# Eleven groups of layer-norm roots by Newton's steps on DVE in place of ACT's square root; six of eight score biases copied by ACT in place of four; the routing's first steps and its Exp in another order

## The chip, the cores and the metric

One core of one Trainium2 chip. The metric is the device time of one execution in microseconds, here the median of three runs. Engines: PE (matrix products), DVE, ACT and POOL (elementwise), SP (issues DMAs).

## The reference

A gated block of cross attention and a mixture of experts, in float32, for 32 sequences of 128 tokens and width 256:

```
x = x + tanh(g0) * xattn(layernorm(x), ctx, mask, bias)      # 16 heads of 16, softmax over 128 keys, q, k, v, o projections with biases
x = x + tanh(g1) * ffn(layernorm(x))                        # 2 shared experts + the best 2 of 8 routed ones, hidden width 512, silu(x w1) * (x w3) w2
layernorm(x) = (x - mean) / sqrt(var + 1e-5)                 # over the 256 features, no scale or shift
router: logits = x rw + eb; the two largest of 8; softmax over the two
```

Both layer norms need one reciprocal root per token: 32 columns of 128 partitions each.

## The kernel before

Tokens of a sequence lie on the 128 partitions. The 32 sequences are worked in 16 pairs, i = 0 to 15. Each engine has its own list of instructions written out by hand, and semaphores tie them. High and low float16 or bfloat16 parts stand for float32 operands of PE, so most products are three matmuls.

**A pair** has eight steps n = 0 to 7 (two sequences times four groups of four heads). In step n PE does the transposed scores of this pair (`scores_t(i, n)`, into one of two banks that ACT has set to the bias with `set_bias`), the values of two steps before, and the plain scores of the next step of the row maxima (`scores(i + 1, ...)`), into one bank, psS. DVE reduces each of these plain scores to row maxima (`maxima`) before PE may write the bank again; four reduces are followed by a clamp, a transpose on PE, and a row that travels by DMA into the stacked queries. ACT takes the exponential of the transposed scores, POOL subtracts its high part (`prob_low`, line 724, 128x512). Between these stand the projections of pair i+2 (keys in step 1, queries in step 3, values in step 7), the output projection of pair i-1, the router of pair i-3, and, from pair 4 on, four units of a shared expert ("fill": PE up, ACT tanh in `fill_gate` line 992, DVE two products in `fill_hidden`, POOL the low part, line 732, PE down). POOL adds the output bias (line 720) in step 4.

**The bias of the plain scores** comes from PE, as a product of an identity with the bias (line 1243, 512 columns), or, for every odd step from pair 5 on (`copied_bias`), from ACT, which copies it into psS (`set_score_bias`, line 946) once `mx_ready` says that the reduce before is done; PE then waits for `score_bias_set`.

**The roots.** A group is 2, 4 or 8 columns: three groups ahead of the loop, then x's groups 4, 5 and 8 (pairs 1, 3, 7) and x1's groups of two pairs (four columns) in pairs 3, 5, ..., 15, and the last one behind the loop. DVE takes mean and variance (`ln_variances`, `var_eps`), ACT the square root (`take_roots`, line 968), which needs a table other than that of Exp and Tanh, DVE the reciprocal and the product with the mean (`ln_scales`, lines 1727 and 1728). `normalise` and `write_row` (ACT and DVE) wait for `ln_ready`. Pairs 3 and 7 have two groups each. In DVE's list `ln_scales` stands between the reduces of steps 2 and 3, in pair 1 behind the query remainders. `ln_link` lets DVE wait for its own last instruction.

**The hand-over.** Behind the loop come the last fill units 48 to 55, the last router rows, and then 9 shared tiles of four units u, 32 routed tiles and 7 half tiles. In a unit PE computes two up products (`up`), ACT the silu, DVE `hidden` and `hidden_low`, PE `down`. Ahead of the first `hidden` DVE does the routing on all 4096 tokens: `best_expert` twice, the sum of the one-hots (PICK_STEP, 14 steps), a difference (EXP_STEP), and `fill_add`. ACT takes Exp of that difference ahead of the first silu; PE counts ranks with 33 matmuls (`ranks`, lines 1551 and 1553) behind `up` of unit 1. `gate_values` (u = 0) needs the Exp, `tile_counts` (u = 1) the ranks.

Of the kernel before, what the change touches and what calls it, by code (L numbers as in the profile page):

```python
# [6 lines left out]
ALU = mybir.AluOpType  # L7
# [25 lines left out]
LATE = NCHUNK - SHARED_CHUNKS  # L33
EPS = 1e-5
RW = D + 4
CLEAR = 10
# [5 lines left out]
FILL = 7  # L42
# [14 lines left out]
def build(nc, x, ctxT, bias_q, bias_t, mask, g_att, g_ffn, attw, qkb, vb, ob,  # L57
          rw, eb, wall, out):
    es = ExitStack()
    with es:  # L60
# [357 lines left out]

        COPIED_FROM = 5

        def copied_bias(n):
            return n >= 8 * COPIED_FROM and n % 2

# [430 lines left out]
        def _(act):  # L854
# [176 lines left out]
            for i in range(NPAIR):  # L1031
                fill, j, r = fill_units(i), i + AHEAD, i - NROW
                if j - 1 < NPAIR:
                    values_high(j - 1)
                exponential(i, 0)
                if i == 3:
                    take_roots(5, 16, 8)
                if i == 7:
                    take_roots(8, 24, 8)
                if i % 2 and i >= 3:  # L1040
                    take_roots(row_group(i - 3), 2 * (i - 3), 4)
                if j < NPAIR:
                    xn_high(j)
                if fill:
                    fill_gate(fill[0])
                exponential(i, 1)
                max_row(i, 1)
                if COPIED_FROM <= i + 1 < NPAIR:
                    set_score_bias(i + 1, 1)
                if j < NPAIR:  # L1050
                    keys_high(j)
                exponential(i, 2)
                if j + 1 < NPAIR and i != 1:
                    normalise(j + 1)
                if fill:
                    fill_gate(fill[1])
                exponential(i, 3)
                if PIECES_IN[i]:
                    piece_high(PIECES_IN[i][0])
                if i:  # L1060
                    out_high(i - 1, bank_out(i - 1))
                if COPIED_FROM <= i + 1 < NPAIR:
                    set_score_bias(i + 1, 3)
                if j < NPAIR:
                    queries_high(j)
                if i == 1:
                    take_roots(4, 8, 8)
                exponential(i, 4)
                if r >= 0:
                    write_row(r)  # L1070
                if fill:
                    fill_gate(fill[2])
                exponential(i, 5)
                if i + 1 < NPAIR:
                    max_row(i + 1, 0)
                if len(PIECES_IN[i]) > 1:
                    piece_high(PIECES_IN[i][1])
                if COPIED_FROM <= i + 1 < NPAIR:
                    set_score_bias(i + 1, 5)
                if j + 1 < NPAIR:  # L1080
                    context_high(j + 1)
                exponential(i, 6)
                if i == 1:
                    normalise(j + 1)
                if r >= 0:
                    rows_high(r, psT)
                if fill:
                    fill_gate(fill[3])
                exponential(i, 7)
                if COPIED_FROM <= i + 1 < NPAIR:  # L1090
                    set_score_bias(i + 1, 7)
# [9 lines left out]
            fill_gate(u + 3)  # L1101
            take_roots(row_group(14), 28, 4)
            write_row(14)
# [20 lines left out]

            act.wait_ge(route, EXP_STEP)
            A.activation(sm[:, 5, :], sm[:, 4, :], ACT.Exp).then_inc(exp_ready, 1)
            def copy_y(t, p, k):
# [17 lines left out]
            def body(r, p, sect, prev, nxt, k):  # L1145
                for u, j, last in steps(r, sect):
# [3 lines left out]
                    else:  # L1150
                        act.wait_ge(hid_ready, u - 1)
                    A.activation(sil[j % 2], pb[2 + 2 * (j % 2)][:, :], ACT.Silu).then_inc(sil_ready, 1)  # L1152
                    if sect == "1":
                        if u in SEND_AT:
                            send_high(SEND_AT[u])
                        for _ in range(HIGHS_AFTER[u]):
                            piece_high(high_at[0])
                            high_at[0] += 1
# [13 lines left out]
        def _(pe):  # L1172
# [57 lines left out]
            def scores(i, b, k):  # L1230
# [9 lines left out]
                if copied_bias(8 * i + n):  # L1240
                    pe.wait_ge(score_bias_set, (8 * (i - COPIED_FROM) + n) // 2 + 1)
                else:
                    mm(bank[:, :], ident16[:, :], bq_f[:, bass.ts(k, 512)], start=True, stop=False, skip_group_check=True)
# [400 lines left out]
            def body(r, p, sect, prev, nxt, k):  # L1644
# [10 lines left out]
                for u, j, last in steps(r, sect):  # L1655
# [25 lines left out]
                    if known(u) and u == 0:  # L1681
                        fill_down_of(8 * FILL - 1)
                    if known(u) and u == 1:
                        ranks()
# [19 lines left out]
        def _(dve):  # L1704
# [19 lines left out]
            def ln_scales(n, at, count):  # L1724
                a = slice(at, at + count)
                dve.wait_ge(ln_std, n)
                ln_link(V.reciprocal(rstd[:, a], std[:, a]))
                V.scalar_tensor_tensor(out=nmr[:, a], in0=mean[:, a], scalar=-1.0, in1=rstd[:, a],
                                       op0=ALU.mult, op1=ALU.mult).then_inc(ln_ready, 1)
# [170 lines left out]
            for i in range(NPAIR):  # L1900
# [29 lines left out]
                if i >= 6 and i % 2 == 0:  # L1930
                    fill_add((i - 6) // 2)

                if more:
                    maxima(i + 1, 0, 2)
                late_stats(i, 3)
                if fill:
                    fill_hidden(fill[1])
                if i == 3:
                    ln_scales(5, 16, 8)
                if i == 7:  # L1940
                    ln_scales(8, 24, 8)
                if i % 2 and i >= 3:
                    ln_scales(row_group(i - 3), 2 * (i - 3), 4)

# [7 lines left out]
                if i == 1:  # L1952
                    ln_scales(4, 8, 8)
                late_stats(i, 4)
# [51 lines left out]
            dve.wait_ge(stats_done, 2 * B)  # L2006
            ln_variances(28, 4, 1.0)
            fill_hidden(u + 3)
            ln_scales(row_group(14), 28, 4)
            write_row(14)  # L2010
# [36 lines left out]

            best_expert(0, lg)
            link(V.scalar_tensor_tensor(out=other, in0=hots[0], scalar=-3.0e38, in1=lg, op0=ALU.mult, op1=ALU.add))
            best_expert(1, other)  # L2050
            assert link(V.tensor_tensor(pick[:, 0:B, :], hots[0], hots[1], ALU.add)) == PICK_STEP
            assert link(V.tensor_tensor(sm[:, 4], sm[:, 2], sm[:, 0], ALU.subtract)) == EXP_STEP
            fill_add(FILL - 1)

            def hidden(u, q):
# [8 lines left out]
            def hidden_low(u, q):  # L2064
                if known(u) and u >= UH:
                    dve.wait_ge(ht_set, u - UH + 1)
                else:
                    dve.wait_ge(hid_ready, u + 1)
                V.tensor_tensor(hlo[q], hid[q], words_high(hid[q]), ALU.subtract).then_inc(hlo_ready, 1)  # L2069


# [112 lines left out]
            def body(r, p, sect, prev, nxt, k):  # L2184
                for u, j, last in steps(r, sect):
                    hidden(u, j % 2)
                    if sect != "H":
                        hidden_low(u, j % 2)
# [7 lines left out]
                    if sect == "1":  # L2196
                        if u == 0:
                            gate_values()
                        elif u == 1:
                            tile_counts()  # L2200
# [69 lines left out]
```

## Time and profile before

| | |
|---|---|
| three runs | 864.68, 868.66, 870.66 us, median 868.66 |
| the profiled execution | 862.14 us, its span 860.4 us |
| granted PE clock, mean | 0.988 of full speed |
| attention stage (pairs) | to about 400 us |
| shared tiles from | about 412 us |
| ACT table loads | 21, 1.28 us each |

Times in rows are us from the span's start. PE's busy time is modelled: a row's end lies behind the slot after which the next matmul can start. What stands in square brackets is the idle time of that engine just before the row and what ended it.

### The profile page before, as it was taken

The numbers are of one execution on the slowest core, as the hardware profiler recorded it, in microseconds if no ns is written. First come the engines' busy times: TensorE is split into PE (matmuls) and PEld (weight loads), VectorE is DVE, ScalarE is ACT, GpSimd is POOL, SyncE is SP. The second block draws the span as 40 slices with busy tenths as digits, with TensorE's granted clock in tenths as the row PEclk, the third lists the DMA queues.
The fourth block names the chain that finished last, engine by engine and source line by source line (L and its number), as shares of the span: only waits on it lengthen the run. The fifth ranks groups of instructions, "written<-read, shape, count | busy, mean of one in ns | idle before, by whom it ended". The sixth has DMA issues, their size and how long they took to land.

```text
span 860.4 us, 23654 instructions
## 1 busy us (share of the span) xinstructions
PE 793.2 (92%) x8705; PEld 688.8 (80%) x8706; DVE 532.7 (62%) x1193; ACT 453.8 (53%) x856; POOL 421.1 (49%) x441
## 2 busy tenths in 40 slices
PE   5787888999999999988899999999999999999992
PEld 4566677888888888887788888888888888888761
DVE  6687878877877777766787667634343433434330
ACT  5688988788888888774144443222222222222231
POOL 6365554656655556562047877023433443344322
PEclk9999999999999999999999999999999999999997
DMA  7754363454534443223046988435545544554432
GB/s 216 192 144 123 79 160 98 109 125 113 120 85 98 117 106 99 46 74 120 6 134 221 306 291 287 119 61 77 70 66 72 71 65 62 74 70 62 58 46 24
DMA packets 114965, 96.09 MB, mean 112 GB/s; under 512 B 59296, under 2 KB 105344, under 8 KB 114880
## 3 DMA queue, kind: packets, MB, share of 16 engines
q1 hardware_dynamic: 97168, 64.05, 31.4%
q0 software_dynamic: 16096, 28.75, 15.9%
q10 hardware_dynamic: 1616, 2.13, 0.8%
q8 instruction: 57, 0.93, 0.5%
q14 instruction: 28, 0.23, 0.1%
HBM read 33.72 MB, written 38.96 MB: 84 GB/s over the span
## 4 chain that ended last, share of the span: by engine, by line
PE 72%; DVE 11%; ACT 6%; issue 5%; DMA 3%; POOL 1%; ACTq 0%; SPq 0%; DVEq 0%; POOLq 0%
PE bank L1571 10%; PE bank L1569 10%; PE bank L1570 10%; PE bank L1618 5%; PE bank L1621 5%; PE bank L1620 5%; PE bank L1193 4%; PE bank L1245 2%; DVE arena L1761 2%; PE bank L1385 2%; PE bank L1387 2%; PE bank L1386 2%; DMA out<-arena 2%; PE bank L1270 2%; PE bank L1227 1%
## 5 line engine op out<-in xcount | busy, mean ns | idle before, releaser
L1569 PE MATMUL bank<-arena 128*128 128x256 f16 x800 | 218.1, 273 | 0.0
L1571 PE MATMUL bank<-arena 128*128 128x256 f16 x800 | 218.1, 273 | 0.0
L1570 PE MATMUL bank<-arena 128*128 128x256 f16 x800 | 218.1, 273 | 0.0
L847 POOL DMA_INDIRECT out<-arena x71 | 110.6, 1558 | 204.4 <-ACT arena L1136 184.2
L2062 DVE TENSOR_TENSOR arena<-arena,bank 128x512 f32<-128x512 f32 x107 | 73.5, 687 | 202.1 <-PE bank L1571 179.9
L724 POOL TENSOR_TENSOR arena<-arena 128x512 f16<-128x512 f32 x128 | 135.6, 1062 | 98.8 <-ACT arena L952 98.1
L1152 ACT ACTIVATE arena<-bank 128x512 f32<-128x512 f32 x107 | 63.8, 597 | 207.5 <-PE bank L1571 198.4
L1761 DVE TENSOR_REDUCE arena<-bank 128x4 f32<-128x512 f32 x128 | 87.6, 686 | 58.1 <-PE bank L1245 57.1
L1618 PE MATMUL bank<-arena 128*128 (+1 forms) x400 | 109.1, 273 | 2.1 <-DVE arena L2069 2.1
L1621 PE MATMUL bank<-arena 128*128 (+1 forms) x400 | 109.0, 273 | 0.0
L1620 PE MATMUL bank<-arena 128*128 (+1 forms) x400 | 109.0, 273 | 0.0
L1571 PEld LDWEIGHTS bank<-arena 128*128 (+1 forms) x800 | 78.3, 98 | 9.1
L1570 PEld LDWEIGHTS bank<-arena 128*128 (+1 forms) x800 | 78.3, 98 | 9.0
L1569 PEld LDWEIGHTS bank<-arena 128*128 (+1 forms) x800 | 78.3, 98 | 9.0
L952 ACT ACTIVATE arena<-bank 128x512 f32<-128x512 f32 x128 | 75.2, 588 | 14.6 <-PE bank L1270 14.5
L835 POOL DMA_INDIRECT xslots<-arena x64 | 70.4, 1100 | 19.4 <-issue 14.6
L942 ACT ACTIVATE bank<-arena 128x512 f32<-128x512 f32 x128 | 76.9, 602 | 4.7 <-ACT arena L932 0.7
L2069 DVE TENSOR_TENSOR arena<-arena 128x512 f16<-128x512 f32 x107 | 74.0, 692 | 4.2 <-ACT arena L1143 0.8
L1136 ACT ACTIVATE arena<-bank,arena 128x256 f32<-128x256 f32 x71 | 30.2, 471 | 77.2 <-PE bank L1621 69.4
L732 POOL TENSOR_TENSOR arena<-arena 128x256 f16<-128x256 f32 x56 | 34.4, 615 | 60.7 <-DVE arena L1827 60.7
L1385 PE MATMUL bank<-arena 128*128 128x256 f16 x224 | 61.5, 275 | 1.6 <-DVE arena L1827 1.6
L1386 PE MATMUL bank<-arena 128*128 128x256 f16 x224 | 61.4, 274 | 0.0
(211 smaller groups left out, 1874.5 us busy)
## 6 DMA issues: line engine op xcount, KB each, us to landing
arena<-arena SPq DMA_DIRECT2D x96, 128.0 KB, 3.8
xslots<-pad_row POOLq DMA_DIRECT2D x10, 1040.0 KB, 5.3
stage<-wall SPq DMA_DIRECT2D x20, 512.0 KB, 5.2
arena<-wall SPq DMA_DIRECT2D x10, 512.0 KB, 6.3
arena<-ctxT SPq DMA_DIRECT2D x16, 256.0 KB, 3.6
xrows<-arena SPq DMA_DIRECT2D x16, 256.0 KB, 3.1
arena<-xrows SPq DMA_DIRECT2D x16, 256.0 KB, 4.9
out<-xs SPq DMA_DIRECT2D x16, 256.0 KB, 5.2
```

The lines of the kernel that those rows point to most:

```text
L724: G.tensor_tensor(flat(prob_lo[n % 4]), flat(prob[n % 4]), words_high(flat(prob[n % 4])), ALU.subtract).then_inc(prob_lo_ready, 1)
L847: G.indirect_dma_start(out, bass.IndirectOffsetOnAxis(ap=tile_id[:, t, w:w + 1], axis=0), ysb[p][:, w, :], None, compute_op=ALU.add).then_ ...
L942: A.activation(psX[n % 2][:, :], bt_f[:, bass.ts(n % NQ, 512)], ACT.Copy).then_inc(bias_set, 1)
L1385: mm(o, hi, a_h[:, c, :], start=(c == 0), stop=False)
L1386: mm(o, hi, a_l[:, c, :], start=False, stop=False)
L1569: mm(o, hi, xh[1 + p][:, c, :], start=(c == 0), stop=False)
L1570: mm(o, hi, xl[1 + p][:, c, :], start=False, stop=False)
L1571: last = mm(o, lo, xh[1 + p][:, c, :], start=False, stop=(c == C - 1))
L1618: mm(o, hi[:, rows_of], w_hi, start=(first and t == 0 and m == 0), stop=False, skip_group_check=True)
L1620: mm(o, hi[:, rows_of], w_lo, start=False, stop=False, skip_group_check=True)
L1621: last = mm(o, hlo[q][:, rows_of], w_hi, start=False, stop=(last_unit and m == 1), skip_group_check=True)
L1761: V.tensor_reduce(mx[:, b, bass.ts(k, QUAD)], bank_s(8 * i + 4 * b + k)[:, :].rearrange("p (h t) -> p h t", h=QUAD), AX.X, ALU.max).then_i ...
```

## The change

1. Groups of roots from pair 1 on are computed on DVE alone. `ln_start` makes a first guess from the bits of the variance (shift right by one, subtract from a constant) and one Newton step; `ln_finish` two more steps and the product with the mean. `ln_start` stands between the reduces of steps 1 and 2 (in pair 1 between those of steps 2 and 3), `ln_finish` where `ln_scales` stood. Behind the loop both stand ahead of `fill_hidden` of unit 51, where `ln_scales` stood behind it. ACT's `take_roots` is kept for the three groups ahead of the loop.
2. From the sixth pair on ACT copies the score biases of steps 1, 2, 3, 5, 6 and 7 (before: 1, 3, 5, 7).
3. `hidden` and `hidden_low` of unit 0 go between the two arg-maxes on DVE; ACT's Exp goes behind the silu of unit 1; PE's `ranks` behind `up` of unit 2; `gate_values` to unit 1.

```diff
-            return n >= 8 * COPIED_FROM and n % 2
+            return n >= 8 * COPIED_FROM and n % 8 in COPIED          # COPIED = (1, 2, 3, 5, 6, 7)
 ACT, in the loop
                 exponential(i, 0)
-                if i == 3:
-                    take_roots(5, 16, 8)
-                if i == 7:
-                    take_roots(8, 24, 8)
-                if i % 2 and i >= 3:
-                    take_roots(row_group(i - 3), 2 * (i - 3), 4)
...
                 exponential(i, 2)
+                if COPIED_FROM <= i + 1 < NPAIR:
+                    set_score_bias(i + 1, 2)
                 if j + 1 < NPAIR and i != 1:
                     normalise(j + 1)
...
                 exponential(i, 6)
+                if COPIED_FROM <= i + 1 < NPAIR:
+                    set_score_bias(i + 1, 6)
...
 ACT, at the hand-over
-            act.wait_ge(route, EXP_STEP)
-            A.activation(sm[:, 5, :], sm[:, 4, :], ACT.Exp).then_inc(exp_ready, 1)
...
                     A.activation(sil[j % 2], pb[2 + 2 * (j % 2)][:, :], ACT.Silu).then_inc(sil_ready, 1)
+                    if known(u) and u == 1:
+                        act.wait_ge(route, EXP_STEP)
+                        A.activation(sm[:, 5, :], sm[:, 4, :], ACT.Exp).then_inc(exp_ready, 1)
 PE
-                    if known(u) and u == 1:
+                    if known(u) and u == 2:
                         ranks()
 DVE
+            def ln_start(n, at, count):
+                a = slice(at, at + count)
+                v, y = var_eps[:, a].bitcast(I32), std[:, a].bitcast(I32)
+                dve.wait_ge(ln_var, n)
+                ln_link(V.tensor_scalar(y, v, 1, None, ALU.logical_shift_right))
+                ln_link(V.tensor_scalar(y, y, -1.0, float(ROOT_START), ALU.mult, ALU.add))
+                ln_newton(at, count, std)
+
+            def ln_newton(at, count, to):
+                a = slice(at, at + count)
+                v, y, d = var_eps[:, a], std[:, a], moments[:, a, 1]
+                ln_link(V.scalar_tensor_tensor(out=d, in0=y, scalar=-0.5, in1=y, op0=ALU.mult, op1=ALU.mult))
+                ln_link(V.tensor_tensor(d, d, v, ALU.mult))
+                ln_link(V.scalar_tensor_tensor(out=to[:, a], in0=d, scalar=1.5, in1=y, op0=ALU.add, op1=ALU.mult))
+
+            def ln_finish(at, count):
+                a = slice(at, at + count)
+                ln_newton(at, count, std)
+                ln_newton(at, count, rstd)
+                V.scalar_tensor_tensor(out=nmr[:, a], in0=mean[:, a], scalar=-1.0, in1=rstd[:, a],
+                                       op0=ALU.mult, op1=ALU.mult).then_inc(ln_ready, 1)
...
+                if i == 3:
+                    ln_start(5, 16, 8)
+                if i == 7:
+                    ln_start(8, 24, 8)
+                if i % 2 and i >= 3:
+                    ln_start(row_group(i - 3), 2 * (i - 3), 4)
 
                 if more:
                     maxima(i + 1, 0, 2)
                 late_stats(i, 3)
                 if fill:
                     fill_hidden(fill[1])
...
-                    ln_scales(row_group(i - 3), 2 * (i - 3), 4)
+                    ln_finish(2 * (i - 3), 4)
 
                 if more:
                     maxima(i + 1, 0, 3)
...
             best_expert(0, lg)
+            hidden(0, 0)
+            hidden_low(0, 0)
```

## Rows read from the trace of the kernel before

**Rows 1.** The page, its first part: busy us (share of the span) and instructions of each engine.
```profile
PE 793.2 (92%) x8705; PEld 688.8 (80%) x8706; DVE 532.7 (62%) x1193; ACT 453.8 (53%) x856; POOL 421.1 (49%) x441
```

**Rows 2.** Windows, pairs 9, 10: length; PE, PEld, DVE, ACT, POOL busy; clock, DMA.
```profile
237.52:261.60 24.08, 22.71 (x314) 20.06 (x313) 18.69 (x41) 20.60 (x43) 13.96 (x16) 1.00 0.38 101
261.60:284.38 22.78, 22.44 (x315) 19.98 (x313) 17.93 (x43) 19.00 (x38) 13.99 (x16) 1.00 0.47 119
```

**Rows 3.** Timelines of ACT and PE, pair 9: start, us, engine, line, operation.
```profile
240.45 0.57 ACT L946 ACTIVATE bank<-arena 128x512 f32<-128x512 f16 x1
...
241.17 0.38 PE L1245 MATMUL bank<-arena 127*128 127x128 f16 x4 [0.93 <-ACT bank L946]
```

**Rows 4.** Groups by line, ACT: count | busy us, mean ns | idle before.
```profile
L968 ACT ACT_TABLE_LOAD x9 | 11.5, 1283 | 0.2
...
L992 ACT ACT_TABLE_LOAD x7 | 9.0, 1283 | 0.1
```

**Rows 5.** Timeline of PE, stalls behind a root: pairs 1 and 15, last root.
```profile
66.94 0.40 PE L1270 MATMUL bank<-arena 128*128 128x128 f16 x4 [2.02 <-ACT bank L942]
...
377.07 0.28 PE L1385 MATMUL bank<-arena 128*128 128x256 f16 x1 [1.59 <-DVE arena L1827]
...
405.77 0.28 PE L1404 MATMUL bank<-arena 128*128 128x256 f16 x1 [1.74 <-POOL arena L732]
```

**Rows 6.** Timeline of PE, end of pair 3.
```profile
113.47 0.20 PE L1358 MATMUL bank<-rwh,arena 128*128 128x8 f16 x2 [2.05 <-DVE arena L1810]
```

**Rows 7.** Timelines of DVE, PE and ACT at the hand-over.
```profile
413.14 0.41 DVE L2041 TENSOR_REDUCE arena<-arena 128x32 f32<-128x256 f32 x1
...
419.26 0.29 PE L1551 MATMUL bank<-arena 128*128 128x264 f16 x1 [0.81 <-DVE arena L2051]
...
423.22 0.28 PE L1618 MATMUL bank<-arena 128*128 128x256 f16 x1 [1.79 <-DVE arena L2069]
...
419.52 0.23 ACT L1126 ACTIVATE arena<-arena 128x32 f32<-128x32 f32 x1 [7.20 <-DVE arena L2052]
```

**Rows 8.** Windows, between pairs 4 and 5.
```profile
139.40:142.60 3.20, 3.20 (x32) 2.76 (x31) 2.03 (x5) 2.67 (x5) 1.41 (x2) 0.51 0.22 70
```

**Rows 9.** Timelines of PE and ACT, pair 10, third and fourth scores.
```profile
266.32 0.39 PE L1245 MATMUL bank<-arena 127*128 127x128 f16 x4
...
269.48 0.38 PE L1245 MATMUL bank<-arena 127*128 127x128 f16 x4
...
265.60 1.08 ACT L893 ACTIVATE arena<-xs,nmr,rstd 128x256 f32<-128x256 f32 x2
...
268.48 0.59 ACT L946 ACTIVATE bank<-arena 128x512 f32<-128x512 f16 x1
```

**Rows 10.** Timelines of DVE and POOL: small DVE operations, pairs 3, 7, 9.
```profile
101.94 0.16 DVE L1728 SCALAR_TENSOR_TENSOR nmr<-moments,rstd 128x4 f32<-128x4 f32 x1
...
199.05 0.44 DVE L1728 SCALAR_TENSOR_TENSOR nmr<-moments,rstd 128x4 f32<-128x4 f32 x1
...
198.86 0.61 POOL L732 TENSOR_TENSOR arena<-arena 128x256 f16<-128x256 f32 x1
...
247.76 0.98 DVE L1768 TENSOR_SCALAR arena<-arena 128x16 f32<-128x16 f32 x1
...
244.73 1.04 POOL L724 TENSOR_TENSOR arena<-arena 128x512 f16<-128x512 f32 x1 [1.35 <-ACT arena L952]
...
247.67 1.04 POOL L724 TENSOR_TENSOR arena<-arena 128x512 f16<-128x512 f32 x1
```

**Rows 11.** Timeline of DVE, reduces and scalings, pairs 9 and 3.
```profile
243.87 0.69 DVE L1761 TENSOR_REDUCE arena<-bank 128x4 f32<-128x512 f32 x1 [0.81 <-PE bank L1245]
...
245.26 0.17 DVE L1727 RECIPROCAL rstd<-std 128x4 f32<-128x4 f32 x1
...
247.03 0.69 DVE L1761 TENSOR_REDUCE arena<-bank 128x4 f32<-128x512 f32 x1 [1.24 <-PE bank L1245]
...
103.21 0.69 DVE L1761 TENSOR_REDUCE arena<-bank 128x4 f32<-128x512 f32 x1 [1.10 <-PE bank L1245]
```

More of the change, by code:

```diff
@@ L34 @@
 EPS = 1e-5
+ROOT_START = 0x5F3759DF
 RW = D + 4
@@ L415, in bank_s @@
             return psC if n < 7 and n % 2 else psS
-        COPIED_FROM = 5
+        COPIED_FROM, COPIED = 5, (1, 2, 3, 5, 6, 7)
         def copied_bias(n):
-            return n >= 8 * COPIED_FROM and n % 2
+            return n >= 8 * COPIED_FROM and n % 8 in COPIED
         def fill_units(i):
@@ L1101, in _ @@
             fill_gate(u + 3)
-            take_roots(row_group(14), 28, 4)
             write_row(14)
@@ L1240, in scores @@
                 if copied_bias(8 * i + n):
-                    pe.wait_ge(score_bias_set, (8 * (i - COPIED_FROM) + n) // 2 + 1)
+                    pe.wait_ge(score_bias_set, len(COPIED) * (i - COPIED_FROM) + COPIED.index(n) + 1)
                 else:
@@ L1937, in _ @@
                     fill_hidden(fill[1])
+                if i == 1:
+                    ln_start(4, 8, 8)
                 if i == 3:
-                    ln_scales(5, 16, 8)
+                    ln_finish(16, 8)
                 if i == 7:
-                    ln_scales(8, 24, 8)
+                    ln_finish(24, 8)
                 if i % 2 and i >= 3:
-                    ln_scales(row_group(i - 3), 2 * (i - 3), 4)
+                    ln_finish(2 * (i - 3), 4)
                 if more:
@@ L1952, in _ @@
                 if i == 1:
-                    ln_scales(4, 8, 8)
+                    ln_finish(8, 8)
                 late_stats(i, 4)
@@ L2007, in _ @@
             ln_variances(28, 4, 1.0)
+            ln_start(row_group(14), 28, 4)
+            ln_finish(28, 4)
             fill_hidden(u + 3)
-            ln_scales(row_group(14), 28, 4)
             write_row(14)
@@ L2046, in best_expert @@
                 link(V.tensor_tensor(hot, ie, over_e(sel), ALU.is_equal))
[L2048 to L2053, printed above, removed]
             def hidden(u, q):
@@ L2069, in hidden_low @@
                 V.tensor_tensor(hlo[q], hid[q], words_high(hid[q]), ALU.subtract).then_inc(hlo_ready, 1)
+            best_expert(0, lg)
+            hidden(0, 0)
+            hidden_low(0, 0)
+            link(V.scalar_tensor_tensor(out=other, in0=hots[0], scalar=-3.0e38, in1=lg, op0=ALU.mult, op1=ALU.add))
+            best_expert(1, other)
+            assert link(V.tensor_tensor(pick[:, 0:B, :], hots[0], hots[1], ALU.add)) == PICK_STEP
+            assert link(V.tensor_tensor(sm[:, 4], sm[:, 2], sm[:, 0], ALU.subtract)) == EXP_STEP
+            fill_add(FILL - 1)
             thr, base, shift = cnt[:, 8], cnt[:, 9], cnt[:, 10]
@@ L2185, in body @@
                 for u, j, last in steps(r, sect):
-                    hidden(u, j % 2)
-                    if sect != "H":
+                    if not known(u) or u:
+                        hidden(u, j % 2)
+                    if sect != "H" and (not known(u) or u):
                         hidden_low(u, j % 2)
@@ L2196, in body @@
                     if sect == "1":
-                        if u == 0:
+                        if u == 1:
                             gate_values()
-                        elif u == 1:
                             tile_counts()
```

2 lines of the change are left out of this document (removed).

## The prediction

> **What bounds the kernel now.** I read the page's engine table first: PE is busy 92% of the 860.4 us, the next engine, DVE, 62% [rows 1]. So time is won where PE stands still, or from its own instructions. Nearly all edits lie in the attention stage (to about 400 us) and at its hand-over to the shared and routed work. I therefore cut the attention stage into pairs, from one key projection to the next [rows 2]: a pair with an even index takes 22.78 us (pair 10 is shown; 8 and 12 are alike), one with an odd index 24.08 (pair 9; 7, 11 and 13 are within 0.1 of it). The reader should see that the odd pair's 1.30 us goes with 1.6 us more of ACT, not with PE, whose count is the same.
>
> In pair 9 ACT's score-bias copy, behind two table loads, ends at 241.02, and PE waits for it 0.93 us [rows 3]. (The modelled end of a PE row lies some 0.16 us behind its slot, so this stall is nearer 1.1.) The groups by line count 9 loads of 1.28 us ahead of roots and 7 ahead of the tanh that follows one [rows 4]; the two others stand ahead of an exponential, in pairs 1 and 3. That makes 18 loads, 23.1 us of ACT, that come and go with the moved roots. The timeline of PE names the other stalls behind a root: 2.02 us in pair 1, 1.59 in pair 15, 1.74 by the last root [rows 5]. Pair 3 is another matter: its large wait, 2.05, is for a DVE subtraction [rows 6]. At the hand-over PE waits 0.81 and 1.79 us, while ACT waits 7.20 for the routing difference ahead of its first gate [rows 7].
>
> **The change part by part.** *Table loads (gain).* Pairs 7, 9, 11, 13 fall to an even pair's time: 4 x 1.3 = 5.2. Pair 1 gives its 2.0, pair 15 1.6, the last root 1.7. Pair 5 gives nothing: its loads fall where PE itself runs slowly, at a granted clock of 0.51 from 139.4 to 142.6 [rows 8]. Pair 3 gives nothing, DVE is its bound. Sum 10.5.
>
> *Hand-over (gain).* Gate 0 no longer waits for the routing, and the rank matmuls come one unit later. DVE starts its routing at 413.14 and PE got the ranks' input at 419.2, 14 steps later [rows 7]; the first arg-max is six of them, so it ends near 415.5. Hidden 0 and its remainder, two passes of 0.7, end by 417, and PE wants them at 418.3, where its wait of 0.81 began. Both stalls go: 0.8+1.8 = 2.6. What would be late next is unit 1's remainder, which DVE reaches some 9.4 us after 413.1, at 422.5, against PE's want near 424, after two more sets of matmuls and the ranks; so nothing. The Exp now stands between two gates and needs a table load before and behind it: 2.6 us of ACT, with little else to do in these units, so 0, and up to 2.6 if that cover were gone. The queues of SP and POOL keep their order, and no row of the hand-over names a DMA: 0.
>
> *Score biases (nothing).* Two more of eight copies per pair from the sixth on, 22 in all: 13 us of ACT, and 22 x 0.21 = 4.7 us less of PE (512 columns at the 2.4 GHz that [rows 2] show as granted). The seventh copy should fit: 0.2 gained. The third does not. ACT is dense there: a copy put in at 265.60, ahead of the normalising, ends at 266.2, and PE starts on it 0.15 later, which is when it starts these scores now, 266.32 [rows 9]. All behind it on ACT (normalising, a gate, an exponential, the output copy) moves by 0.54, so the copy of 268.48 ends at 269.6, where PE wanted it at 269.48: 0.3 lost. Together 0 per pair; from -0.43 (both matmuls saved) to +0.3.
>
> *Newton's steps on DVE (cost).* Eleven groups move. Each had a reciprocal and one scaling; each now has 12 linked operations, five in a first part, seven in a second, none reading PSUM. The scaling shows the price: 0.16 us where POOL is idle, some 0.20 from start to start. Beside POOL the same instruction takes 0.44 us and ends at 199.49, where POOL's subtraction, which had begun ahead of it at 198.86, ended at 199.47; the clamp of 16 columns takes 0.98 and ends at 248.74, POOL's at 248.71 [rows 10]. All ten such cases that I looked at end so. POOL's next operation is queued and starts at once, so where POOL runs without a gap it lets one DVE operation through per operation of its own. In pair 9 it runs so from 244.73 to 248.71, and the second part starts at 245.26 [rows 10, 11]: five of its seven operations end at about 245.8, 246.4, 247.0, 247.7 and 248.7, the other two by 249.1. The reduce of the fourth scores, at 247.03 before, starts 2.1 late. The first part's 1.0 us has 0.81 idle [rows 11]. The clamp behind the reduce had itself waited 0.8 for POOL and may not now, so I take 1.8 late (1.3 to 2.1), and since DVE's list is full from there until the heads are normalised, and PE waits for that, PE loses the same. ACT's row copy waits for the same result, and behind it stand the sixth exponential and its successors, which are late by no more than PE is.
>
> The Trainium skill ("SBUF — State Buffer", section "SBUF: two separate sides") states a rule that speaks against this change: DVE and GpSimd share one port pair as "an exclusive lock", held for the whole instruction, also against a DVE operation with two SBUF inputs. By it all the steps wait, as I sum them; without it the sum would be that of the first rival.
>
> Pairs 5, 9, 11, 13: 4 x 1.8 = 7.2. Pair 7 has two groups: 19 operations at 0.2 = 3.8, five that wait for POOL, 3.3, less the four old ones, 0.9, less the idle 0.81+1.24 of rows 11: 4.1. Pair 3, also two: 24 x 0.2 = 4.8, waits of 2.5, less 0.7 for the old, less the idle 1.10 [rows 11]: 5.5, all passed on, since PE ends that pair waiting for DVE [rows 6]. Pair 1: 2.0 more, of which part fits: 1.3. Pair 15 has no reduces left: 0.6. Last group: 11 operations, now ahead of the hidden values of unit 51: 2.0, against the 1.7 gained. Sum 20.7.
>
> **Sum.** 20.7 - 10.5 - 2.6 = +7.6 us. Against the profiled execution's 862.14 that is 869.7; that execution lies 6.5 under the median of the three runs, 868.66, and on the median's footing I forecast 876.3. A measurement of this kernel can tell about 1% from no change, 8.7 us.
>
> **The rivals.** (a) *Faster: the second part fits* (0.27). If POOL does not hold the short operations up, or lets several through, seven need 1.4 us, and the two old ones with the idle time behind them are 0.53+1.24 = 1.8; below that the reduce is on time and odd pairs equal even ones. That is the point from which it decides. The cost is then 4 x 0.2 + 1.9 (pair 7) + 3.0 (pair 3) + 0.3 (pair 1) + 2.0 = 8.0, the balance -5.1: 863.6; with all bias matmuls saved -9.8: 858.9. For it: the waits seen are of one or two operations, never of seven. Against it: the operation of 0.44 us is the second of two in a row.
>
> (b) *PE's clock falls* (0.10). Behind a stall PE ran 3.2 us at half clock [rows 8], which costs 1.6; pairs 3 and 7 would have stalls of over 3 us. Three to five times 1.6 more: 881 to 884. Against it: the waits of 0.93 left their pair's clock at 1.00 [rows 2, 3].
>
> (c) *The copies hurt* (0.10). ACT is late by 0.54 from the third copy on and does not catch up: 11 x 0.3 = 3.3, 879.6. For it: ACT has only 22.78 - 19.00 = 3.8 us of idle time in pair 10 [rows 2] for 1.1 more. Against it: the sixth copy waits for its reduce, and there ACT catches up.
>
> (d) *It does not do what it says* (0.03): table loads stay, because tanh, exponential and copies do not share one. Then the 10.5 is missing: 887. Only roots stand between two loads today, so this is unlikely.
>
> **How the numbers follow.** The forecast has 0.50; its own range is 869 to 882 (1.3 to 2.1 for an odd pair, copies at -0.2 to +0.2, pair 3 by one us either way). Over 877.3 counts as slower: 0.20 of the 0.50, the rest within 1%. (a): 0.15 faster (under 860), 0.12 within. (b): 0.10 slower. (c): 0.06 slower, 0.04 within. (d): 0.03 slower. Together faster 0.15, within 1% 0.46, slower 0.39. For 8 in 10 the range takes in most of (a) and of (b): 861 to 885.
>
> **What would show it.** Table loads: 5 where the page had 21. Pair lengths: even ones near 22.8, pairs 9, 11, 13 near 24.6, pair 7 near 27, pair 3 some 5 us longer than now; odd ones at 22.8 would be (a). On DVE the second part's seven operations should span over 3 us, single ones lasting 0.4 to 1.0, and the fourth scores' reduce should follow without idle time. PE's wait for the score-bias copy should be gone at the second scores and small at the third and fourth; over 0.5 would be (c). The two stalls at the hand-over should be gone. The prediction is wrong if the new operations keep 0.17 us beside POOL, or if DVE is late and PE does not wait for it.

## The result, and the profile after

The changed kernel takes 871.9 us (median of 17 runs, 868.01 to 879.69), the kernel before 864.68 us (17 runs, 860.42 to 871.32): a ratio of 1.008, with a 95% interval of 1.0052 to 1.0107, or 7.2 us more. The forecast was 7.6 us more. The profiled execution of the changed kernel took 873.31 us with a span of 871.6 us, 11.2 us over the span of before. Of these 11.2 us, 2.5 are that the profiled execution of before lay so far under its median, and 1.4 that this one lies over its own.

The page's engine table of the changed kernel, and ACT's groups of table loads (columns as in [rows 1, 4]):

```profile
PE 793.9 (91%) x8683; PEld 691.7 (79%) x8684; DVE 563.5 (65%) x1303; ACT 443.9 (51%) x851; POOL 422.9 (49%) x441
```
```profile
L1146 ACT ACT_TABLE_LOAD x2 | 2.6, 1283 | 1.6 <-PE bank L1568 1.6
L997 ACT ACT_TABLE_LOAD x1 | 1.3, 1283 | 1.9 <-issue 1.9
L1026 ACT ACT_TABLE_LOAD x1 | 1.3, 1283 | 0.0
L1149 ACT ACT_TABLE_LOAD x1 | 1.3, 1283 | 0.0
```

Five loads are left, so the change does what it says. PE has 22 matmuls fewer, DVE 110 operations more and 31 us more to do.

Windows of the changed kernel, cut from one key projection to the next: pair 9, pair 10, pair 3, and two stretches inside pair 3 and at its end (columns as in [rows 2]).

```profile
249.95:274.09 24.14, 22.44 (x313) 19.99 (x311) 21.30 (x50) 19.56 (x41) 13.93 (x16) 1.00 0.40 101
274.09:296.21 22.12, 21.94 (x314) 20.00 (x311) 17.74 (x44) 19.49 (x41) 13.99 (x16) 1.00 0.50 122
95.63:126.94 31.31, 22.29 (x258) 17.62 (x257) 22.95 (x59) 16.09 (x31) 10.90 (x11) 0.79 0.40 103
108.30:115.80 7.50, 5.31 (x42) 3.95 (x43) 5.54 (x21) 3.48 (x7) 2.55 (x3) 0.54 0.31 56
122.40:126.30 3.90, 3.90 (x29) 3.16 (x28) 1.73 (x4) 1.56 (x4) 1.04 (x1) 0.60 0.47 175
```

Pair 3 of the kernel before, for comparison:

```profile
96.29:117.48 21.19, 17.97 (x260) 14.79 (x258) 16.88 (x39) 17.15 (x34) 11.91 (x12) 1.00 0.55 139
```

Cut in this way, the two spans compare as follows (us; the forecast column holds the terms of the recorded sum).

| stretch | before | after | difference | forecast |
|---|---|---|---|---|
| pair 1 | 21.27 | 22.15 | +0.9 | -0.7 |
| pair 3 | 21.19 | 31.31 | +10.1 | +5.5 |
| pair 5 | 23.31 | 24.65 | +1.3 | +1.8 |
| pair 7 | 24.17 | 26.76 | +2.6 | +2.8 |
| pairs 9, 11, each | 24.08 | 24.15 | +0.1 | +0.5 |
| pairs 6, 8, 10, 12, each | 22.78 | 22.12 | -0.7 | 0 |
| start of pair 13 to the first matmul of unit 0 | 81.31 | 82.99 | +1.7 | -0.2 |
| from there to the end | 448.01 | 446.13 | -1.9 | -2.6 |
| up to the end of pair 0; pairs 2 and 4 | | | -1.9; +0.9 | 0 |

Pair 3 alone accounts for most of the loss. A good part of it isn't idle time: PE's busy time there grew from 17.97 to 22.29 us for the same matmuls, at a granted clock of 0.79 in place of 1.00. Cut into windows of 1 us, it shows three stretches at half clock (1.2 GHz): 3.4 us across its start (2.6 of them inside the pair), 6.8 inside the fourth window above and 3.4 inside the fifth.

The second part of the Newton steps in pair 9, the timelines of DVE and POOL (start, us, engine, line, operation):

```profile
256.92 0.68 DVE L1741 SCALAR_TENSOR_TENSOR moments<-std 128x4 f32<-128x4 f32 x1
257.63 0.54 DVE L1742 TENSOR_TENSOR moments<-moments,var_eps 128x4 f32<-128x4 f32 x1
258.21 0.65 DVE L1743 SCALAR_TENSOR_TENSOR std<-moments,std 128x4 f32<-128x4 f32 x1
258.89 0.65 DVE L1741 SCALAR_TENSOR_TENSOR moments<-std 128x4 f32<-128x4 f32 x1
259.57 0.96 DVE L1742 TENSOR_TENSOR moments<-moments,var_eps 128x4 f32<-128x4 f32 x1
260.57 0.16 DVE L1743 SCALAR_TENSOR_TENSOR rstd<-moments,std 128x4 f32<-128x4 f32 x1
260.76 0.16 DVE L1749 SCALAR_TENSOR_TENSOR nmr<-moments,rstd 128x4 f32<-128x4 f32 x1
260.84 0.69 DVE L1782 TENSOR_REDUCE arena<-bank 128x4 f32<-128x512 f32 x1
```
```profile
256.54 1.04 POOL L725 TENSOR_TENSOR arena<-arena 128x512 f16<-128x512 f32 x1 [1.88 <-ACT arena L953]
257.54 0.61 POOL L733 TENSOR_TENSOR arena<-arena 128x256 f16<-128x256 f32 x1
258.11 1.41 POOL L721 TENSOR_TENSOR xs<-xs,arena 128x256 f32<-128x256 f32 x2
259.48 1.04 POOL L725 TENSOR_TENSOR arena<-arena 128x512 f16<-128x512 f32 x1
```

POOL runs five operations without a gap from 256.54 to 260.52, and five DVE operations of four columns end at 257.60, 258.17, 258.86, 259.54 and 260.53, each within 0.03 us of the end of a POOL operation (the row with x2 holds two, the first ending near 258.84). Once POOL stands still, the same operations take 0.16. The reduce from PSUM at 260.84 comes 3.9 us after the first of the seven, where seven free ones, 0.20 us from start to start, would take 1.4 (an estimate).

PE's waits, pairs 3, 9 and one far behind the hand-over:

```profile
106.21 0.39 PE L1240 MATMUL bank<-arena,ident 128*128 128x512 f16 x1 [2.88 <-DVE arena L1782]
...
110.49 0.61 PE L1240 MATMUL bank<-arena,ident 128*128 128x512 f16 x1 [3.15 <-DVE arena L1782]
...
121.31 0.20 PE L1355 MATMUL bank<-rwh,arena 128*128 128x8 f16 x2 [2.68 <-DVE arena L1831]
...
261.59 0.39 PE L1240 MATMUL bank<-arena,ident 128*128 128x512 f16 x1 [1.13 <-DVE arena L1782]
...
454.88 0.28 PE L1615 MATMUL bank<-arena 128*128 128x256 f16 x1 [1.39 <-DVE arena L2092]
```

### The profile page after: what moved, and what is told of

Same layout as the page of the kernel before. It is cut to its first block, busy times and chain, and to the rows that moved or that the text cites. A ratio compares the mean times of both kernels' runs of the same rounds, so it can differ in the third digit from the quotient of the medians.

```text
span 871.6 us, 23747 instructions
## 1 busy us (share of the span) xinstructions
PE 793.9 (91%) x8683; PEld 691.7 (79%) x8684; DVE 563.5 (65%) x1303; ACT 443.9 (51%) x851; POOL 422.9 (49%) x441
## 4 chain that ended last, share of the span: by engine, by line
PE 70%; DVE 16%; issue 5%; ACT 4%; DMA 3%; POOL 1%; SPq 0%; ACTq 0%; POOLq 0%; DVEq 0%
PE bank L1568 9%; PE bank L1567 9%; PE bank L1566 9%; PE bank L1615 5%; PE bank L1618 5%; PE bank L1617 5%; PE bank L1190 3%; PE bank L1242 2%; DVE arena L1782 2%; DMA out<-arena 2%; PE bank L1382 2%; PE bank L1383 2%; PE bank L1384 2%; PE bank L1267 2%; PE bank L1321 2%
```

## The experiments

### One part at a time

`newton_only` has the roots alone, `copies_only` the score biases alone, `order_only` the hand-over alone. `copies_and_order` is the changed kernel with its roots back on ACT:

```
-                if i % 2 and i >= 3:
-                    ln_start(row_group(i - 3), 2 * (i - 3), 4)     (and ln_finish)
+                    take_roots(row_group(i - 3), 2 * (i - 3), 4)   (ACT)
+                    ln_scales(row_group(i - 3), 2 * (i - 3), 4)    (DVE)
```

> The kernel before with the Newton steps on DVE alone (eleven groups of roots), score biases four of eight and the routing's order as before. Theory A (the two traces: pairs 0 to 12 grew by 11.4 us although the copies took about 0.6 us from each of eight pairs, so the roots cost more than the whole change): 13 us slower than the kernel before, about 878, with some 10 us of it in pair 3 and nothing lost in even pairs. Theory B (the recorded forecast's terms, where the copies are worth nothing and the order 2.6 us): 10 us slower, with 5.5 us in pair 3.

> The kernel before with six of eight score biases copied by ACT from the sixth pair on, nothing else. Theory A (the even pairs of the changed kernel are 0.65 us shorter, and they hold no roots): each of the pairs 6 to 14 is 0.5 to 0.65 us shorter and pair 5 about as much, so 5 us faster, about 860. Theory B (the recorded forecast: what PE no longer issues, ACT's copies make it wait for): 0, within 1 us of the kernel before.

> The kernel before with only the routing's first steps, its Exp and the first hidden product in the changed order. Theory A (in the changed kernel the stalls of 0.98 and 1.95 us at the hand-over are gone, and one of 1.56 us stands 32 us later): 1.4 us faster. Theory B (the recorded forecast): 2.6 us faster, with no new stall.

> The changed kernel with its roots back on ACT's square root at their old places. Theory A: the sum of the copies (5 us) and the order (1.4 us), 6.4 us faster than the kernel before and 13.5 us faster than the changed kernel, about 858. Theory B (the recorded forecast): 2.6 us faster than before. Theory C (the even pairs are shorter only since a table load or a wait of the roots no longer stands ahead of them): no faster than before beyond the order's part.

| kernel | median us | before | ratio (95% interval) |
|---|---|---|---|
| newton_only | 879.98 | 864.22 | 1.018 (1.0141 to 1.0219) |
| copies_only | 859.52 | 864.22 | 0.9958 (0.9926 to 0.999) |
| order_only | 862.06 | 864.22 | 0.9987 (0.9952 to 1.0022) |
| copies_and_order | 859.95 | 864.22 | 0.9952 (0.9917 to 0.9987) |

Newton's steps cost 15.8 us, more than either theory had said; the copies give 4.7 (theory A); the order 2.2, between 1.4 and 2.6, with an interval that holds no change too. The profiled executions are clearer on the order: from the first matmul of unit 0 to the end, the eleven kernels with the new order take 444.8 to 446.7 us, the three with the old one 447.7 to 448.1. The window of pair 9 with the copies and the order alone, then those of pairs 3 and 9 with the Newton steps alone:

```profile
234.96:258.38 23.42, 22.22 (x314) 20.09 (x312) 17.98 (x41) 21.65 (x44) 13.95 (x16) 1.00 0.42 104
```
```profile
97.46:128.72 31.26, 22.22 (x258) 17.50 (x257) 22.96 (x59) 16.09 (x31) 10.90 (x11) 0.80 0.39 103
254.54:278.45 23.91, 22.60 (x316) 20.03 (x313) 20.83 (x50) 18.56 (x39) 14.02 (x16) 1.00 0.39 102
```

The copies take 0.66 us from an odd pair as from an even one (24.08 to 23.42, 22.77 to 22.11). Newton's steps cost pair 3 its 10.1 us with or without the copies. Pair 7 took 28.86 us with the Newton steps alone (clock 0.88), 4.7 more than before. In a pair with one group they are 0.17 better than ACT's root where the copies are missing (23.91 against 24.08) and 0.72 worse where they are there (24.14 against 23.42): PE arrives earlier at a reduce that DVE delays.

### What a step costs beside POOL, and how many there are

```
(narrow_bias)
-                G.tensor_tensor(xs[:, 2 * n + b, :], xs[:, 2 * n + b, :], obr, ALU.add)
+                G.tensor_tensor(xs[:, 2 * n + b, 0:1], xs[:, 2 * n + b, 0:1], obr[:, 0:1], ALU.add)
(two_steps, in ln_finish)
-                ln_newton(at, count, std)
                 ln_newton(at, count, rstd)
```

> The changed kernel, with POOL's addition of the output bias one column wide in place of 256 (it leaves out the rest of the output bias; its instructions and signals are all there). Theory A (a small DVE step of the roots waits for a whole POOL instruction, one DVE step let through per POOL instruction): the steps that took 0.65 us beside the bias additions take 0.2, the second part of a single group (256.92 to 260.92) gets 1 us shorter, the odd pairs from 5 to 13 up to 0.7 us each, pairs 3 and 7 one us or more; 3 to 6 us faster than the changed kernel. Theory B (the steps cost by their number alone, and POOL does not matter): within 1 us of the changed kernel, about 872.

> The changed kernel with two of Newton's three steps (it leaves out the second; three DVE instructions fewer in each of eleven groups). Theory A (which POOL instructions the steps meet sets the price): the second part of a single group loses its first three instructions, which took 0.7, 0.54 and 0.65 us, and the odd pairs get up to 0.7 us shorter each, pair 7 some 2 us, pair 3 some 3 us with a clock nearer to full; 6 to 9 us faster than the changed kernel. Theory B (number alone, 0.2 us an instruction): 0.6 us a group on DVE, of which half reaches PE: 3 us faster.

`narrow_bias` leaves out the output bias in all columns but the first, so its output is not that of the reference; all instructions and signals are there. It took 861.56 us against 866.99 (ratio 0.9964, 0.9926 to 1.0002), `two_steps` 866.83 against 866.99 (0.9971, 0.9932 to 1.001); the changed kernel stands at 1.008. By these ratios `narrow_bias` is some 10 us faster than the changed kernel, beyond theory A's 3 to 6, and `two_steps` some 9, at the upper end of its 6 to 9; each ratio is known to some 3 us either way, so both are away from theory B's 1 and 3. Time beyond theory A's terms was saved in pair 1 (2.2 and 1.3 us) and in pair 4, which ran at full clock in both profiled executions (25.84 us, against 27.36 at 0.94), which may be chance. DVE in pair 9 of `narrow_bias`, and POOL beside it:

```profile
250.45 0.68 DVE L1741 SCALAR_TENSOR_TENSOR moments<-std 128x4 f32<-128x4 f32 x1
251.17 0.54 DVE L1742 TENSOR_TENSOR moments<-moments,var_eps 128x4 f32<-128x4 f32 x1
251.74 0.16 DVE L1743 SCALAR_TENSOR_TENSOR std<-moments,std 128x4 f32<-128x4 f32 x1
251.94 0.16 DVE L1741 SCALAR_TENSOR_TENSOR moments<-std 128x4 f32<-128x4 f32 x1
252.13 0.17 DVE L1742 TENSOR_TENSOR moments<-moments,var_eps 128x4 f32<-128x4 f32 x1
```
```profile
251.07 0.61 POOL L733 TENSOR_TENSOR arena<-arena 128x256 f16<-128x256 f32 x1
251.64 0.33 POOL L721 TENSOR_TENSOR xs<-xs,arena 128x1 f32<-128x1 f32 x2
252.96 1.04 POOL L725 TENSOR_TENSOR arena<-arena 128x512 f16<-128x512 f32 x1 [0.98 <-ACT arena L953]
```

The same DVE steps that took 0.65, 0.65 and 0.96 us now take 0.16, 0.16 and 0.17, and the next reduce starts 2.16 us after the first step of the part, not 3.92. No DVE instruction was changed. This shows that POOL sets their price. Pairs 9 and 11 fell from 24.14 to 23.09, and with two steps to 23.08, so that each is now under ACT's 23.42. Pair 3 moved less than it should have: 29.36 and 30.21, where theory A had said 3 us less for two steps, with a clock nearer to full. Its clock stayed at 0.77 and 0.79.

### Two groups in one pair

```
(doubles_on_act)
+                if i == 3:
+                    take_roots(5, 16, 8)        (ACT; ln_scales on DVE)
+                if i == 7:
+                    take_roots(8, 24, 8)
```

> The changed kernel with the roots of the two groups of eight columns that share a pair with a group of four (pairs 3 and 7) back on ACT, the other nine groups by Newton's steps. Theory A (what costs is two chained groups in one pair, which stall PE for 3 us twice and let its granted clock fall): pair 3 falls from 31.3 us to 24 or less with its clock back over 0.9, pair 7 from 26.8 to 25; 8 us faster than the changed kernel, about 864. Theory B (DVE is full and a single group is enough to bring the same stalls): pair 3 stays over 27 us, 3 us faster.

It took 869.83 against 866.99, ratio 1.0043 (1.0004 to 1.0081), about 3 us faster than the changed kernel, theory B's size; the two intervals overlap, so that this difference may be chance. Pair 3 is 26.29 us, between the two theories; pair 7 is 25.45. The window of pair 3:

```profile
96.60:122.89 26.29, 20.27 (x260) 16.54 (x257) 20.45 (x49) 17.41 (x34) 11.93 (x12) 0.87 0.47 122
```

Half of pair 3's loss is the second group's, and half is there with one. Of the 5.1 us that remain over before's 21.19, PE's busy time is 2.3 (20.27 against 17.97), at a clock of 0.87.

### The clock

```
(busy_pe, ahead of scores(i + 1, 0, 1) and scores(i + 1, 0, 2) of pair 3)
+                    pe.wait_ge(x1_ready, 4)
+                    for _ in range(12):
+                        mm(psH[:, :], ident16[:, :], bq_f[:, 0:512], start=True, stop=True, skip_group_check=True)
```

> The changed kernel with twelve 512-column matmuls of no use into a free bank in each of PE's two 3 us stalls of pair 3 (at 103.2 and 107.2 of the changed kernel's trace), at 0.22 us each. Theory A (the granted clock falls to 0.50 for 7.5 us from 108.3 because PE stood still twice just before): that stretch is gone, the stalls are filled and not longer, and pair 3 falls from 31.3 us to 27.5 to 28.5, the run 3 us below the changed kernel's. Theory B (the clock falls whatever PE does there): pair 3 stays at 31 us, or grows where the added matmuls end later than DVE.

The median was 875.73 us against 862.57, ratio 1.0124 (1.0077 to 1.017), and pair 3 took 31.92 us, so the expected gain didn't come. The edit was not well aimed: the two stalls stand ahead of the third and the fourth scores, and the fillers landed ahead of the second and the third. The first block ran while PE had work. The second filled the first stall, and the second stall remained. PE's wait there, and the window of the slow stretch behind it:

```profile
120.83 0.58 PE L1240 MATMUL bank<-arena,ident 128*128 128x512 f16 x1 [2.96 <-DVE arena L1790]
```
```profile
120.90:124.90 4.00, 4.00 (x35) 2.97 (x36) 3.47 (x10) 1.89 (x5) 2.19 (x2) 0.57 0.15 37
```

Cut into windows of 1 us, the stretch at half clock in mid-pair is 3.4 us long with one stall filled, and begins as the remaining stall ends; in the changed kernel it is 6.8 us long and begins during the second stall. This speaks for idle time as the cause, but it is no proof. In `narrow_bias` the same two stalls were shorter (1.91 and 2.63 us), and pair 3 still had two stretches of 6.8 us. And kernels with ACT's roots, which have no new stall in pair 3, ran 3.4 us of it at half clock in three of six profiled executions (`copies_only` 22.58 us, `order_only` 22.55, `late_two_first` 22.83, clock 0.92 to 0.93; the others, with the kernel before, 21.18 to 21.20 at 1.00). How much of pair 3's slow clock the stalls cause is open. It was not tried with both stalls filled.

### Where the steps run

In `first_place` ln_finish stands right behind ln_start, ahead of the reduce of the third scores. In `roots_on_pool` POOL does the steps (on copies and order as changed).

```
(first_place, pairs 3 to 15, odd)
                     ln_start(row_group(i - 3), 2 * (i - 3), 4)
+                    ln_finish(2 * (i - 3), 4)
(roots_on_pool, the step; pool_start behind fill_low(fill[0]), pool_finish behind prob_low(i, 2))
+                pool_link(G.tensor_tensor(d, y, y, ALU.mult))
+                pool_link(G.tensor_tensor(d, d, v, ALU.mult))
+                pool_link(G.tensor_scalar(d, d, -0.5, 1.5, ALU.mult, ALU.add))
+                pool_link(G.tensor_tensor(to[:, a], d, y, ALU.mult))
```

> The changed kernel with both parts of the Newton steps in the first place (before the reduce of the third scores) in pairs 3, 5, 7, 9, 11, 13, 15; pair 1 as changed. Theory A (the price is the POOL instructions that the steps meet): in a single group nine of the twelve steps run where POOL stands still (254.7 to 256.5), so the group takes 3.3 us of DVE in place of 5.3, and the odd pairs become 0.5 to 1 us shorter than 24.15. Theory B (the price is how long one chain holds up one reduce that PE waits for): 3.3 us at one place stall PE more than 1.3 and 4 at two, and the odd pairs become 0.5 to 1 us longer, pairs 3 and 7 two us longer.

> The copies and the order as changed; the Newton steps of the same eleven groups on POOL in place of DVE (DVE makes the first guess right behind the variances, two small instructions; POOL does 14 small ones, in two parts around its third low half of the probabilities). Theory A (the roots cost only since DVE's queue stands ahead of PE; POOL has 8 us to spare in a pair): with the table loads gone and no step in DVE's queue, the odd pairs come within 0.5 us of the even ones (22.1), and it is 4 us faster than the copies and the order with ACT's roots, about 856. Theory B (POOL's small instructions take 0.3 us or more each and hold up the low halves that PE waits for, and hold DVE off in the same way): each odd pair 2 us longer than with ACT's roots, about 872.

`first_place`: 869.67 against 862.57, ratio 1.0062 (1.002 to 1.0103). Its median ratio is only 0.002 under the changed kernel's, within the intervals, but pairs 9 and 11 are 22.85, 1.3 us shorter than 24.15 and more than theory A had said; pair 7 is 25.31, 1.45 shorter. Theory B falls for these. Pair 3 didn't become two us longer either, as theory B had said, but nothing was won there: one chain of two groups made one wait of 6.25 us in place of 2.88 and 3.15, and the pair took 31.16.

```profile
106.61 0.61 PE L1240 MATMUL bank<-arena,ident 128*128 128x512 f16 x1 [6.25 <-DVE arena L1782]
```

`roots_on_pool`: 880.57 against 866.99, ratio 1.016 (1.0109 to 1.0211), slower than the changed kernel. Windows of its pairs 9 and 10, and one of its steps:

```profile
252.03:274.68 22.65, 22.11 (x313) 20.00 (x311) 17.53 (x38) 19.48 (x41) 16.68 (x30) 1.00 0.43 108
274.68:297.11 22.43, 22.15 (x314) 20.02 (x311) 17.83 (x46) 19.56 (x41) 14.02 (x16) 1.00 0.49 121
```
```profile
257.31 0.20 POOL L746 TENSOR_TENSOR moments<-std 128x4 f32<-128x4 f32 x1
```

The steps start 0.28 us apart on POOL (0.20 on DVE). Pair 9 is only 0.2 longer than pair 10, as theory A had said; but even pairs cost 0.3 more than 22.11 (they now hold the first guess), and pairs 1, 3 and 7 take 23.75, 30.11 and 26.58 us, against 21.33, 21.18 and 23.51 with ACT's roots. There PE waits for POOL's low half of the probabilities, which stands behind the steps in POOL's list: 1.64 and 2.62 us in pair 1, 4.52 in pair 3, 2.83 in pair 7. So POOL holds PE up as DVE does.

### A version that beats both

`late_two_steps` puts together what was better in each pair: ACT's root in pairs 1 to 7; from pair 9 on, Newton's steps on DVE with the second of three left out. `late_two_first` has both parts in the first place as well.

```
+                if i % 2 and 3 <= i < 9:
                     take_roots(row_group(i - 3), 2 * (i - 3), 4)
...
+                if i % 2 and i >= 9:
+                    ln_start(row_group(i - 3), 2 * (i - 3), 4)
+                    ln_finish(2 * (i - 3), 4)                  (late_two_first)
```

> ACT's square root for the groups of pairs 1 to 7, Newton's steps on DVE, two of the three (the second left out), for the single groups of pairs 9, 11, 13, 15 and the last one; copies and order as changed. From the pairs of the earlier runs (single pair 23.09 with two steps against 23.42 with ACT's root; pair 13 to the first shared expert 78.07 against 80.87): 3.4 us faster than the copies and the order with ACT's roots. Rival (the tail of that run was short by chance of the clock): within 1 us of it.

> As the kernel with two Newton steps in pairs 9 to 15 and last, but both parts in the first place. Theory A (free of POOL there, nine steps take 1.9 us at 254.4 to 256.3): pairs 9 and 11 at 22.7 us or less, 1 to 2 us faster than with the parts apart. Theory B (one chain of 1.9 us before one reduce stalls PE more): 23.4 or more.

`late_two_steps` took 855.41 us against 862.57, ratio 0.9895 (0.9842 to 0.9948), with pairs 9 and 11 at 23.09. Against `copies_and_order` that is some 5 us by the ratios, where 3.4 was expected, with intervals that overlap. `late_two_first` took 851.29, ratio 0.9863 (0.9819 to 0.9906), 11.3 us faster than the kernel before. The two totals don't tell the two places apart; the pairs do. The pairs 9 and 10 of `late_two_first`, and the steps beside POOL:

```profile
236.44:258.55 22.11, 21.93 (x313) 19.98 (x311) 18.28 (x47) 19.59 (x41) 14.02 (x16) 1.00 0.46 110
258.55:280.67 22.12, 21.94 (x314) 19.99 (x312) 17.74 (x44) 19.49 (x41) 13.99 (x16) 1.00 0.50 122
```
```profile
240.85 0.33 DVE L1742 TENSOR_SCALAR std<-var_eps 128x4 int32<-128x4 int32 x1
...
242.61 0.16 DVE L1756 SCALAR_TENSOR_TENSOR nmr<-moments,rstd 128x4 f32<-128x4 f32 x1
```
```profile
240.11 1.04 POOL L725 TENSOR_TENSOR arena<-arena 128x512 f16<-128x512 f32 x1 [0.48 <-ACT arena L953]
243.03 1.04 POOL L725 TENSOR_TENSOR arena<-arena 128x512 f16<-128x512 f32 x1 [1.88 <-ACT arena L953]
```

All nine steps lie in POOL's gap between 241.15 and 243.03 but for the first, which waits out POOL's operation (0.33); they are done by 242.77. The pair with a group of roots is now as long as one without, 22.11 us. The roots cost those pairs nothing any more. Two Newton steps leave a relative error of some 5e-6 in the root (each squares the error of the guess, 3.4% at most, and multiplies it by 1.5), three of some 3e-11, before float32 rounding; whether 5e-6 is enough is a question of the use, not of the time. With all three steps in this place pair 9 takes 22.85.

## Why the prediction was right or wrong

The total came out 0.4 us from the forecast, and that closeness is luck, since its misses cancel: too little for pairs 3 and 1, the hand-over's gain a little too large, and nothing booked for the even pairs, which gave 0.66 each.

**Table loads.** Five are left, as said; the waits behind a root are gone. The 18 loads and 23.1 us of the working take in loads that stayed: from 21 to five is 16, or 20.5 us. No term of the sum used them.

**Newton's steps, one group.** The pattern is the one read from [rows 10]: five of seven operations end with a POOL operation's end, and the part takes 3.9 us against the 3.84 that the sum had (245.26 to 249.1). `narrow_bias` shows it causal. The Trainium skill ("SBUF — State Buffer", section "SBUF: two separate sides") has the port pair that VectorE and GpSimd share as an exclusive lock, held for a whole instruction, which a VectorE operation with two SBUF inputs needs too. By that rule the second part's seven operations, which all have two, wait beside POOL, and the trace agrees, with 0.54 to 0.96 us for four columns, and 0.16 without POOL. The cost was right with the copies there: 0.72 us over ACT's root in pair 9, and 1.8 forecast less the 1.3 gained is 0.5.

**Pair 3 (mis-sized: 5.5 forecast, 10.1 measured).** The idle part was right: the pair's growth without PE's busy time is 10.1 - 4.3 = 5.8. What failed is that the sum let PE run at full clock. Rival (b) had priced this, at 1.6 for each fall of 3.2 us, and given it 0.10; in pair 3 there were a stretch of 6.8 us and two of 3.4, which come with the 4.3 us of busy time. One stretch of 3.4 us, worth 1.4 to 1.6, comes in some executions of kernels without these stalls too, so not all of the 4.3 need be the change's. The forecast's ground against it, that a wait of 0.93 had left the clock at 1.00 [rows 3], said nothing on waits of 3 us.

**Pair 1 (mis-sized).** ACT's wait of 2.02 [rows 5] went, as forecast, but two waits for DVE's reduce came, 1.33 and 2.68 us (in `first_place`, 1.33 and 0.96, pair 1 took 21.36). So the cost there is about 2.9, where the sum had 1.3: "part fits" was an assumption with no row behind it.

**Pair 7** took 2.6 us more against a forecast of 4.1 - 1.3 = 2.8, with 0.9 of it in PE's busy time (clock 0.94). Without the copies the pair took 4.7 more (28.86 us at 0.88). The steps cost more than summed and the copies took back what the forecast had at nothing; here two misses cancel. **Pair 5** cost 1.3, against 1.8.

**Score biases (mis-sized: 0 forecast, -0.66 a pair).** The forecast's reading of the third and fourth copies holds. PE and ACT of the changed kernel, pair 10:

```profile
278.99 0.38 PE L1242 MATMUL bank<-arena 127*128 127x128 f16 x4
...
282.39 0.38 PE L1242 MATMUL bank<-arena 127*128 127x128 f16 x4
```
```profile
278.26 0.58 ACT L947 ACTIVATE bank<-arena 128x512 f32<-128x512 f16 x1
...
281.66 0.59 ACT L947 ACTIVATE bank<-arena 128x512 f32<-128x512 f16 x1
```

From the pair's first key projection the third scores start at 4.90 (before 4.88), the fourth at 8.30 (before 8.04): 0.26 lost, 0.3 forecast. But PE of before stood still twice right behind, ahead of these:

```profile
272.26 0.27 PE L1262 MATMUL bank<-ident,arena 128*16 128x128 f32 x1
...
274.97 0.18 PE L1290 MATMUL bank<-arena 128*128 128x17 f16 x1 [0.24 <-DVE arena L1780]
```

They are 0.28 and 0.40 us by the slots, both behind DVE, and neither is there after. PE comes 0.26 later to a result that is ready by then, so the delay is absorbed and the saved matmul counts: the sixth scores are 0.44 ahead of before, the seventh 0.66. The step that failed is that a delay was passed on to the pair's end without asking which wait behind it would swallow it.

**End of the attention stage.** Forecast -0.2 (pair 13, pair 15, last root), measured +1.7. The same code took 81.30 us in `doubles_on_act` and 81.33 in `busy_pe`, as in the kernel before (81.31), all at a granted clock of 1.00, against 82.99 at 0.98 here. PE was busy 1.7 us longer here than in either of the two (74.45 against 72.77 and 72.78). `order_only`, which changes nothing ahead of unit 0, took 82.85 at 0.98. So the 1.7 is the clock of one execution, and the stretch is worth nothing or little. With ACT's roots it took 80.87 after the copies.

**Hand-over.** Both stalls went, as forecast (0.81 and 1.79 of [rows 7]). Hidden 0 was taken up at 429.11, after a wait of 0.24 for PE. But the tail gained 1.9, not 2.6, and has a wait of 1.39 us at 454.88 that it lacked, for the remainder of a hidden value behind a 1.2 us subtraction of a weight piece on DVE. "What is late next: nothing" looked one unit ahead; the delay surfaced 30 us later. It is there too in `order_only`, `copies_and_order` and `late_two_first`, 1.39 us each.

**Rivals.** (a) fell: the steps don't run through beside POOL. (b) in part: the clock was lower in pairs 3 and 7, beside the forecast mechanism and not in its place; that the stalls were the cause is not shown. (c) fell: the copies help. (d) fell: five loads.

## What to carry to other kernels

A chain of small DVE operations costs what POOL is doing beside it: here 0.2 us a step in POOL's gap, 0.55 to 1.0 beside its elementwise operations, so its place in the order is worth more than its length. Price such a chain at each place by the two timelines, and keep the old form in the stages where the engine that it moves to already holds up PE. When a change delays a step, look for the waits behind it before passing the delay on; and where the sum makes new stalls of several us, work out the time with the matmuls behind them at the lower clock too, as a second case.

## What the runs showed of the hardware that was not expected

An operation of POOL that is one column wide (0.33 us for two) let DVE's small operations pass at 0.16 us. A DVE step is held by how long POOL's instruction lasts, and not by their number.

The half-clock stretches of PE in the attention stage lasted 3.4 or 6.8 us (both in pair 3 of the changed kernel), and one of 3.4 us came in pair 3 of `copies_only`, `order_only` and `late_two_first`, where the same instructions ran at 1.00 in three other kernels. A single profile of an early pair is therefore good to some 1.6 us only, whereas pairs 6 and 8 to 12 repeat within 0.03 us over all kernels with the same work.
